# Weight-quadrant sums made by accumulating transfers, and transfers issued from three queues

## The diff under test

Base blocks of weights alone are loaded from the queue of SyncE, one buffer for a block. The second quadrant of a sum is brought by a transfer from the queue of GpSimd that adds onto the buffer in SBUF (`add_raw`); as it can only add, signs of token sums, evictions and low-rank sums are turned. The stores of sums and pieces, the reloads of the tokens (now in three parts at three moments), and the remaining loads are issued from GpSimd as well; the loads of q, k and v for attention and the first token blocks from ScalarE. The first step works in two halves, with semaphores of their own, and TensorE's wait for the constants is moved to the first use of them.

```diff
-RAWS = {P1: [(0, 0)], P2: [(1, 0)], P5: [(0, 0), (0, 1)], P6: ["t1", (1, 1)],
-        P3: [(1, 1)], P7: [(0, 1), (1, 1)], P4: ["t2", (1, 0)]}
+BASE = {P1: (0, 0), P2: (1, 0), P5: (0, 0), P6: "t1", P3: (1, 1), P7: (0, 1), P4: "t2"}
+ADDED = {P5: (0, 1), P6: (1, 1), P7: (1, 1), P4: (1, 0)}
...
-                for r, what in enumerate(RAWS[prod(f)]):
-                    n = raw_no[w, r]
-                    k = n % NRAW
-                    if n >= NRAW:
-                        w0, r0 = raw_pair[n - NRAW]
-                        sync.wait_ge(S["w_lo"], w0 + 1)
-                        if r0 == 1 and w0 in store_no:
-                            sync.wait_ge(S[f"tst{k}"], 16 * store_no[w0])
-                    if what in ("t1", "t2"):
-                        ws = ((m * NPH + 2 * (P5 if what == "t1" else P6) + q) * 4) + s
-                        sync.wait_ge(S[f"tst{raw_no[ws, 1] % NRAW}"], 16 * store_no[ws])
-                        src = (d_t1 if what == "t1" else d_t2)[m][q, s]
-                    else:
-                        src = d_w[m][what[0], what[1], q, s]
-                    sync.dma_start(out=WR[:, k * 1024:(k + 1) * 1024],
-                                   in_=src).then_inc(S[f"raw{k}"], 16)
+                m, q, pi = f // NPH, f % 2, prod(f)
+                k = w % NRAW
+                if w >= NRAW:
+                    sync.wait_ge(S["w_lo"], w - NRAW + 1)
+                    if w - NRAW in store_no:
+                        sync.wait_ge(S[f"tst{k}"], 16 * store_no[w - NRAW])
+                if pi in (P6, P4):
+                    ws = (m * NPH + 2 * (P5 if pi == P6 else P6) + q) * 4 + s
+                    sync.wait_ge(S[f"tst{ws % NRAW}"], 16 * store_no[ws])
+                    src = (d_t1 if pi == P6 else d_t2)[m][q, s]
+                else:
+                    src = d_w[m][BASE[pi][0], BASE[pi][1], q, s]
+                sync.dma_start(out=raw(w), in_=src).then_inc(S[f"raw{k}"], 16)
...
+            load_first()
+            for w in range(1, NPAIR):
+                load_raws(w)
+        @block.gpsimd
...
+        def _(pool):
             def store_sum(w):
                 f, s = w // 4, w % 4
                 dst = (d_t1 if prod(f) == P5 else d_t2)[f // NPH][f % 2, s]
-                sync.wait_ge(S["w_sum"], pre[w])
-                sync.dma_start(out=dst, in_=raw(w, 1)).then_inc(
-                    S[f"tst{raw_no[w, 1] % NRAW}"], 16)
+                pool.wait_ge(S[f"add{w % NRAW}"], 16 * acc_no[w])
+                if has_eye(w):
+                    pool.wait_ge(S["eye"], eyes[w])
+                pool.dma_start(out=dst, in_=raw(w)).then_inc(S[f"tst{w % NRAW}"], 16)
+            def add_raw(w):
+                f, s = w // 4, w % 4
+                m, q, (i, j) = f // NPH, f % 2, ADDED[prod(w // 4)]
+                k = w % NRAW
+                pool.wait_ge(S[f"raw{k}"], 16 * (w // NRAW + 1))
+                pool.dma_start(out=raw(w), in_=d_w[m][i, j, q, s],
+                               accum_op=ALU.add).then_inc(S[f"add{k}"], 16)
...
+            def load_x11(m, p):
+                pool.wait_ge(S["s_lo"], ((m - 1) * 7 + P7) * 4 + p + 1)
+                pool.dma_start(out=xq(0, 0, p), in_=d_x[0][:, p * 1024:(p + 1) * 1024]
+                               ).then_inc(S[f"x11_again_{p}"], 16)
+            def load_x12(m):
+                pool.wait_ge(S["s_lo"], ((m - 1) * 7 + P3) * 4 + 4)
+                pool.dma_start(out=xq(0, 1), in_=d_x[1]).then_inc(S["x12"], 16)
+            def load_x21(m):
+                pool.wait_ge(S["s_lo"], ((m - 1) * 7 + P5) * 4 + 4)
+                pool.wait_ge(S["s2_sum"], (m - 1) * 4 + 4)
+                pool.dma_start(out=xq(1, 0), in_=d_x[2]).then_inc(S["x21"], 16)
...
+            pool.wait_ge(S["w_lo"], 2)
+            pool.dma_start(out=xq(0, 1), in_=d_x[1]).then_inc(S["x12"], 16)
+            pool.wait_ge(S["x12"], 16)
+            pool.dma_start(out=xq(1, 1), in_=d_x[3]).then_inc(S["x22"], 16)
+            pool.dma_start(out=xq(1, 0), in_=d_x[2]).then_inc(S["x21"], 16)
+            pool.dma_start(out=I128[:], in_=d_i128[:]).then_inc(S["const_ld"], 16)
+            pool.dma_start(out=MSK[:], in_=d_msk[:]).then_inc(S["const_ld"], 16)
+            pool.dma_start(out=RB[:], in_=d_rb[:]).then_inc(S["const_ld"], 16)
             for t in range(NPAIR):
                 f, s = t // 4, t % 4
                 m, ph = f // NPH, f % NPH
-                if t + 4 < NPAIR:
-                    load_raws(t + 4)
-                if t + 2 < NPAIR and prod((t + 2) // 4) in STORED:
-                    store_sum(t + 2)
+                if t + 4 < NPAIR and prod((t + 4) // 4) in ADDED:
+                    add_raw(t + 4)
+                if t + 3 < NPAIR and prod((t + 3) // 4) in STORED:
+                    store_sum(t + 3)
...
+                if m in (MQ, MK) and (ph, s) == (9, 2):
+                    load_x21(m + 1)
+                if m in (MQ, MK) and (ph, s) == (10, 2):
+                    load_x12(m + 1)
+                if m in (MQ, MK) and (ph, s) == (12, 0):
+                    for p in range(4):
+                        load_x11(m + 1, p)
...
-            pe.wait_ge(S["const_ld"], 48)
-            for t in range(NPAIR):
+            def first_unit(c, j):
+                sh = slot(0, 0)[:, c * 512:(c + 1) * 512].bitcast(F32R)
+                sl = slot(0, 1)[:, c * 512:(c + 1) * 512].bitcast(F32R)
+                wh = wslot(0, 0)[:, c * 512:(c + 1) * 512].bitcast(F32R)
+                wl = wslot(0, 1)[:, c * 512:(c + 1) * 512].bitcast(F32R)
+                jj = slice(j * 128, (j + 1) * 128)
+                pe.matmul(bank(j), wh[:, jj], sh, start=(c == 0), stop=False)
+                pe.matmul(bank(j), wh[:, jj], sl, start=False, stop=False)
+                return pe.matmul(bank(j), wl[:, jj], sh, start=False, stop=False)
+            pe.wait_ge(S["w_lo_first"], 1)
+            pe.wait_ge(S["s_lo_first"], 1)
+            for j in range(4):
+                first_unit(0, j)
+            pe.wait_ge(S["w_lo"], 1)
+            pe.wait_ge(S["s_lo"], 1)
+            for j in range(4):
+                inst = first_unit(1, j)
+            inst.then_inc(S["mm"], 1)
+            for t in range(1, NPAIR):
...
+                if has_eye(w):
+                    act.wait_ge(S["eye"], eyes[w])
+                elif w in acc_no:
+                    act.wait_ge(S[f"add{w % NRAW}"], 16 * acc_no[w])
+                else:
+                    act.wait_ge(S[f"raw{w % NRAW}"], 16 * (w // NRAW + 1))
                 if w >= 2:
                     act.wait_ge(S["mm"], w - 1)
                 act.copy(out=wslot(w, 0).bitcast(F32R),
-                         in_=raw(w, n_raws(w) - 1)).then_inc(S["w_hi"], 1)
+                         in_=raw(w)).then_inc(S["w_hi"], 1)
...
+            def load_k(b):
+                if b:
+                    act.wait_ge(S["score"], b)
+                if b % 8 == 0:
+                    for ph in ((2, 3, 8, 9) if b == 0 else (10, 11, 12, 13)):
+                        z = piece(MK, ph)[0]
+                        act.wait_ge(S[f"pst{z}{ph % 2}"], 16 * piece_count[MK, ph])
+                act.dma_start(out=KT.rearrange("p (g t) -> p g t", g=4),
+                              in_=d_qk[MK][:, :, b * 256:(b + 1) * 256]
+                              .rearrange("g p t -> p g t")).then_inc(S["k_ld"], 16)
...
+            def first_high(c):
+                act.wait_ge(S["x11_0" if c else "x_first"], 16)
+                act.copy(out=slot(0, 0)[:, c * 512:(c + 1) * 512].bitcast(F32R),
+                         in_=xq(0, 0)[:, c * 512:(c + 1) * 512]
+                         ).then_inc(S["s_hi" if c else "s_hi_first"], 1)
+                act.wait_ge(S["raw0" if c else "raw_first"], 16)
+                act.copy(out=wslot(0, 0)[:, c * 512:(c + 1) * 512].bitcast(F32R),
+                         in_=raw(0)[:, c * 512:(c + 1) * 512]
+                         ).then_inc(S["w_hi" if c else "w_hi_first"], 1)
...
+                        load_q(b + 1)
...
+                        b = SC_AT.index(at)
+                        take_scores(b, ib + (2 if u == 11 else 0))
+                        if b + 1 < 16:
+                            load_k(b + 1)
...
+                        if (b + 2) % 8 > 1:
+                            load_v(b + 2)
...
-                    inst = dve.tensor_tensor(raw(w, 1), raw(w, 1), raw(w, 0), op=ALU.subtract)
-                inst.then_inc(S["w_sum"], 1)
...
+                    dve.tensor_tensor(shape(acc(z[1], q)), ps, shape(acc(z[0], q)),
+                                      op=ALU.subtract).then_inc(S["ev_dve"], 1)
+                elif pi == P6:
+                    add(z[1], z[1], ALU.subtract)
+                    add(z[0], z[0]).then_inc(S["ev_dve"], 1)
+                elif pi == P7:
                     add(z[1], z[1])
-                    add(z[0], z[0]).then_inc(S["ev_dve"], 1)
+                    add(z[0], z[0], ALU.subtract).then_inc(S["ev_dve"], 1)
...
```

(145 more changed lines are left out.)

72 lines of the change are left out of this document (25 added, 47 removed).

## What the kernel has to compute

```python
# x: (1, 8192, 2048); Wq, Wk, Wv, Wo, base_w: (2048, 2048); all float32
q, k, v = ((x @ W.T).reshape(1, 8192, 16, 128) for W in (Wq, Wk, Wv))
scores = einsum('bshd,bsgd->bshg', q, k) / sqrt(128)   # between the 16 heads of one token
attn = softmax(scores, axis=-1)
x = layernorm(x + einsum('bshg,bsgd->bshd', attn, v).reshape(1, 8192, 2048) @ Wo.T)
result = x @ base_w.T + base_b
gate = top_2_of_softmax(x @ router_w.T + router_b)      # 8 experts, rank 16 each
mid = einsum('nd,edr->ner', x, lora_A) * gate
out = layernorm(x + result + 2 * einsum('ner,erd->nd', mid, lora_B))
```

## Where the time went without the edit

| | |
|---|---|
| median of 3 runs | 1930.69 us (1928.71 to 2077.45) |
| the profiled execution | 1923.95 us |
| span of its slowest core (core 5) | 1922.4 us (cores 1903.1 to 1922.4) |
| TensorE busy with matmuls | 1735.3 us, 90% of the span |
| VectorE busy | 1071.1 us, 56% |
| ScalarE busy | 594.8 us, 31% |
| `weight_sum` subtractions (L784) | 160 of 1220 ns, 195.2 us |
| queue of SyncE | 364.57 MB, 58.2% of the time of 16 DMA engines |
| HBM | 190 GB/s over the span |

### One profiled run, no edit

One profiled execution on the slowest core, in us unless ns is written; L12 is line 12 of the kernel. 1 busy time (PEld: TensorE's weight loads), 2 busy tenths in 40 slices (PEclk: granted clock), 3 DMA queues, 4 the chain that ended last, 5 costly groups with the idle time before them and its releaser, 6 DMA issues.

```text
span 1922.4 us, 21560 instructions; the slowest of 8 cores (1903.1 to 1922.4 us)
## 1 busy us (share of the span) xinstructions
PE 1735.3 (90%) x7688; PEld 1430.0 (74%) x7688; DVE 1071.1 (56%) x1006; ACT 594.8 (31%) x680; POOL 0.2 (0%) x4
## 2 busy tenths in 40 slices
PE   1999997999999799968898999999978999999994
PEld 1887785888778688756676788887866887887773
DVE  1366654636665454555664542377656444766675
ACT  1322222232222224423232435422233262222332
POOL 0000000000000000000000000000000000000000
PEclk9999998999999889978798999999988999999997
DMA  8258748635874875567746564477344533774462
GB/s 264 90 164 263 236 159 273 216 132 164 264 231 161 278 236 187 180 214 231 218 151 189 176 212 148 139 255 259 136 153 154 186 110 109 231 219 154 157 205 109
DMA packets 124312, 365.94 MB, mean 190 GB/s; under 512 B 10416, under 2 KB 43312, under 8 KB 119984
## 3 DMA queue, kind: packets, MB, share of 16 engines
q1 hardware_dynamic: 124208, 364.57, 58.2%
HBM read 289.03 MB, written 75.50 MB: 190 GB/s over the span
## 4 chain that ended last, share of the span: by engine, by line
PE 61%; DMA 23%; DVE 6%; issue 3%; ACT 2%; SPq 2%; DVEq 1%; ACTq 0%
PE PS L432 55%; DMA t<-WR 12%; DVE WH L789 2%; DMA WR<-wq 2%; DMA WR<-wk 2%; DMA MISC<-v_rows 2%; DMA MISC<-k_rows 2%; PE PS L478 2%; DMA RB<-rb 2%; PE PS L441 2%; PE PS L506 1%; DVE AC L802 1%; PE PS L450 1%; SPq L270 1%; ACT WH L590 1%
## 5 line engine op out<-in xcount | busy, mean ns | idle before, releaser
L432 PE MATMUL PS<-WH,SR 128*128 128x512 f32 x4032 | 966.9, 401 | 26.4 <-DVE WH L789 26.3
L432 PEld LDWEIGHTS PS<-WH,SR 128*128 128x128 f32 x4032 | 777.8, 194 | 194.2 <-issue 34.5
L432 PE MATMUL PS<-SR,WH 128*128 128x512 f32 x2688 | 641.1, 402 | 77.4 <-DMA RB<-rb 40.6
L789 DVE TENSOR_TENSOR WH<-WR,WH 128x1024 fp32r<-128x1024 f32 x280 | 342.6, 1223 | 625.1 <-ACT WH L590 624.9
L432 PEld LDWEIGHTS PS<-SR,WH 128*128 128x128 f32 x2688 | 524.1, 196 | 193.9 <-issue 85.1
L590 ACT CAST WH<-WR 128x1024 fp32r<-128x1024 f32 x280 | 293.2, 1048 | 957.3 <-PE PS L432 885.5
L784 DVE TENSOR_TENSOR WR<-WR 128x1024 f32<-128x1024 f32 x160 | 195.2, 1220 | 145.7 <-DMA WR<-wq 55.7
L856 DVE TENSOR_TENSOR SR<-XR,SR 128x1024 fp32r<-128x1024 f32 x140 | 170.8, 1220 | 25.7 <-ACT SR L613 25.5
L802 DVE TENSOR_TENSOR AC<-PS,AC 128x2048 f32<-128x2048 f32 x80 | 181.0, 2283 | 5.3 <-PE PS L506 5.3
L613 ACT CAST SR<-XR 128x1024 fp32r<-128x1024 f32 x140 | 146.5, 1047 | 73.2 <-DVE XR L841 72.5
L441 PE MATMUL PS<-MISC 128*128 128x128 f32 x256 | 39.5, 320 | 36.7 <-DMA MISC<-k_rows 36.7
(11 more groups left out here) (78 smaller groups left out, 344.0 us busy)
## 6 DMA issues: line engine op xcount, KB each, us to landing
t<-WR SPq DMA_DIRECT2D x80, 512.0 KB, 6.2
WR<-t SPq DMA_DIRECT2D x80, 512.0 KB, 5.7
WR<-wq SPq DMA_DIRECT2D x72, 512.0 KB, 5.2
WR<-wk SPq DMA_DIRECT2D x72, 512.0 KB, 5.1
WR<-wv SPq DMA_DIRECT2D x72, 512.0 KB, 5.8
WR<-wo SPq DMA_DIRECT2D x72, 512.0 KB, 4.7
WR<-bw SPq DMA_DIRECT2D x72, 512.0 KB, 5.1
XR<-xq SPq DMA_DIRECT2D x7, 2048.0 KB, 23.6
```

The source lines that it names most:

```text
L432: inst = pe.matmul(out, stat, mov, start=(first and c == 0 and n == 0), stop=(last and c == 1 and n == 2))
L789: dve.tensor_sub(wslot(w, 1).bitcast(F32R), raw(w, n_raws(w) - 1), wslot(w, 0).bitcast(F32R)).then_inc(S["w_lo"], 1)
```

## Measured

The edit saved 4.9% of the run time.

The changed kernel takes 1834.55 us, the median of 9 runs (1829.71 to 1869.37); the kernel before, run beside it, 1932.02 us. The ratio is 0.9505, 95% interval 0.948 to 0.953: faster by 5%. The profiled execution's slowest core has a span of 1829.9 us, against 1922.4 us before. In some executions, whatever the kernel, the cores of one die (0 to 3 or 4 to 7) run at a lower granted clock than the others; ratios leave these executions out, and on the third chip, where cores 4 to 7 were so in nearly every execution of the kernel before too, cores 0 to 3 are compared.

The account below looks back on a forecast made before the run. The prediction took TensorE to bound the kernel, with its waits to be won: 1931 - 27 (start) - 50 (other waits at the clock's price) + 10 (adding transfer), about 1864 us, range 1822 to 1940 us.

Parts of the forecast that it names:

- The start: TensorE's wait for the constants at the kernel's start: dropped, with the first step halved, TensorE starts near 13 us: 27 us.
- The weight blocks: TensorE's 62.8 us of waits for low parts of weight blocks: half, 31 us, was forecast to go.
- the term that was put at nothing: VectorE's 195 us of subtractions, removed by the change: counted for nothing, as VectorE isn't the bound.
- two reasons: For the weight blocks' 31 us: token reloads are spread out, and weight loads no longer stand behind stores.
- k and v: Attention's k and v loads leave a queue with weight loads and stores ahead: two thirds of 53 us, 35 us.
- The price of the clock: A removed TensorE wait gives back about three quarters of its length, as the clock falls: 66 us yield about 50 us.
- The adding transfer: The transfer that adds weight blocks in SBUF must read its target too; no row prices it, charged 10 us.
- the rival: Adding transfers cost DMA engines three times a plain one, P5 and P6 steps lengthen, near 1980 us; slower by over 2%: 0.16.

## Afterwards

### Why the prediction was right in direction and range, and too small in size

The forecast was 1864 us, from 1822 to 1940; the kernel took 1834.6 us, 97 us less than before where 67 us were forecast. The ratio of 0.9505 is that of a kernel whose TensorE waits less, and hardly anything else: the span less TensorE's waits, times the granted clock, is 1655 us before and 1657 us after.

**The main cause.** TensorE's waits, averaged over the eight cores, fell from 161.5 to 49.1 us: 28 us at the start, 58 us for the low parts of weight blocks, 28 us for k and v. The mean span fell by 92.5 us. The time was won in two ways that largely stand in for each other. With the sums left on VectorE but three queues, the token reloads spread out and the new start, the waits were 61.4 us and the time about 0.948 of before (one run). With the adding transfers alone, one queue for the rest and the old start, they were 91.3 and, on another chip, 88.5 us, and the ratios 0.948 and 0.9515. Both together, 0.9505 and, on another chip, 0.947. The likely common root is a short run-ahead: two loads, a store, token reloads and attention's loads all passed in one order through one queue, and a block of a sum held two of six buffers.

**The start: right in size, but not by itself.** The prediction took the first matmul from 40.6 to 13 us, worth 27 us; it went to 13.8 us. Made alone in the kernel before, this gave 14 us (ratio 0.9925), as the wait for weight blocks was 84.7 us where it had been 66.5, a part of which may be the chip's. It seems that the 27 us are only kept when the loads behind it can come sooner too.

**The weight blocks: the step that was mis-sized, by the term that was put at nothing.** The prediction took half of 62.8 us, 31 us, for two reasons, the token reloads and the place behind the stores, and counted VectorE's 195 us of subtractions for nothing. Measured, 55.8 us of the 62.8 went on that core. With three queues and spread reloads but the sums still on VectorE, half did go, from 66.5 to 32.7 us in the mean of the cores; with the adding transfers as well 8.1 us were left. The two runs stand on different chips, but the difference, 24.6 us, is what the forecast lacked. It did not count that a sum made in place holds one buffer for the whole time, so that the loads run six steps ahead instead of three, nor that VectorE's pass delays a block. In the kernel with adding transfers and one queue, 160 VectorE passes of the same length put back, which change no value, cost 1.4 points (0.9657 against 0.9515 on one chip), the waits rising from 88.5 to 118.1 us. An engine 56% busy still stands in the chain between a block's landing and its first matmul.

Of the two reasons given, the reloads hold: the waits right behind them were 24.0 us before, 3.7 us with three queues and spread reloads, 15.7 us with the adding transfers and the reloads as before, and none with both. The stores hold only in small part: with the 80 stores of sums alone moved to GpSimd's queue the ratio was 0.993, about 13 us.

**k and v: too high by ten, and the reason not the only one.** 35 us were forecast to go of 53, as the loads leave the one queue; 25 us went on that core. With three queues and the sums on VectorE 41 us of 52 went in the mean of the cores. But with the adding transfers alone 31 us went too, though these loads stayed in the one queue. Why the changed kernel keeps 24.1 us, more than the 10.5 us with the sums on VectorE, is open; it is not the adding, as with a plain second load it was 26.8 us.

**The price of the clock: right.** A stretch of 20 us with 1.5 us of waiting ran at a granted clock of 1.00, a full one at 0.91, and three quarters of a removed wait were taken to come back. The sum charged this on 66 us and took the 27 us of the start whole, so that 77 of 93 us, 0.83, were counted as won. The mean granted clock fell from 0.945 to 0.936 and the span fell by 92.5 us for 112.4 us of waits, 0.82. That the two agree so closely is in part luck, as the three quarters rest on two stretches of 20 us.

**The adding transfer: charged 10 us, and it ended no wait.** Its price is high, as the rival feared: with the adding left out the queue took 193 us less of the 16 engines, 1.2 us for each of 160 transfers on a plain 1.6 us, a factor of 1.8, and the DMA engines were full in a 20 us stretch of a stored product. But TensorE's waits were the same with and without it, 49.1 and 50.1 us. The rival needed a factor of three and a full path. A step lasts nearly 6 us (24 matmuls in 5.7 us), so a base load issued up to six steps ahead and an adding one issued four steps ahead leave room for a landing of 5 us and one of 9 us behind it. That accumulation has to be issued from GpSimd is stated by the Trainium skill, "DMA: Bandwidth & Descriptors", section "SWDGE vs HWDGE vs iDMA"; no run here tried another engine for it.

**The three queues.** The same page of the Trainium skill, in the section "Issuing engines are not separate DMA queues", states that "Initiating DMAs on multiple engines concurrently will only save the time on the sequencer it takes to initiate the DMA". Read as a forecast for three queues it would have given little. The run with three queues, spread reloads and the sums on VectorE had 61.4 us of waits where the new start alone, on the same chip, had 152.4, so for this kernel more was saved. The likely reason is the time that an issue stands behind the semaphore waits of others in program order: before, SyncE's queue waited some 268 us for things other than buffers of the ring; with three queues it waits for the ring's buffers alone until its last load.

Of the 30 us by which the forecast fell short, 10 are this charge, and about 11 are the waits on the slowest core, 106 us less instead of 93, at the price of the clock. The remaining 9 us are not traced; 5 of them lie between the profiled execution, 92.5 us shorter, and the medians.

**The suspect that fell.** In the kernel before, SyncE's queue waited 197 us on one core for stores of sums to give a buffer free. With those stores alone moved to GpSimd's queue this was 12.6 us on the same core, but its wait for the ring's other buffers rose by 215 us, and the ratio was 0.993. A large wait in a queue is not the bottleneck just because it is large.

What stays open: how the gain of the adding transfers divides between the buffers freed and the loads issued one step earlier (with VectorE's passes in place both are worth 3.4 points); how the gain of the three queues divides between the queues and the spread reloads; how much both halves together gain over one, as the changed kernel and the halves ran on different chips; and whether the higher granted clock of 0.98 with the adding left out belongs to the transfers, to the operands or to the chip. A kernel with three queues, sums on VectorE and more buffers was not tried.

### What to carry to other kernels

List the waits of the busiest engine before summing gains from busy times, and ask of each what would have to be issued earlier for it to vanish; a single in-order queue and a ring in which one operand takes two buffers are the first places to look. Two remedies for one wait do not add up: here either gave nearly all of 5%, though the traces show that each ended in part different waits. A transfer that adds onto its buffer is dear for the DMA engines and cheap for the kernel, as long as it is issued far enough ahead, and an earlier start is worth its length only if the loads behind it move up too.

### What the runs showed of the hardware

- An adding transfer of 512 KB takes about 2.8 us of all 16 DMA engines where a plain one takes 1.6 us (the queue that held nothing but the 160 adding ones: 25.0% of 1818.1 us, 2.84 us each), and lands 7.7 to 9.1 us after its issue.
- The granted clock moves with the waits only in part: with fewer waits its mean fell from 0.945 to 0.936 on the first chip, while on the second cores of two kernels with fewer waits had up to 0.983 in the profiled executions against 0.964 of the kernel before. On the third, cores 0 to 3 had 0.95 in the kernel before and in the changed one alike.
- A TensorE at a lower clock waits less. In three executions on one chip cores 0 to 3 had a granted clock of 0.95 and cores 4 to 7 of 0.91 to 0.92 with the same work, and the waits were 52.6 and 41.1 us (changed kernel), 99.5 and 86.1 us (adding transfers with VectorE passes), 150.2 and 138.0 us (stores of sums apart); with all cores at 0.96, in the new start alone, they were 152.7 and 152.2 us. Waits are compared between cores at the same clock.
- The same two kernels, adding transfers without and with the VectorE passes, had equal waits in the means of eight cores when each was profiled on a chip of its own (91.3 and 92.8 us), and 88.5 and 118.1 us on one chip. In part this was the clock: over cores 0 to 3 alone the first two are 88.5 and 99.5 us.
